# Four GAT layers on a sorted edge list: a new order inside the edge-placement loops, and a bounds check on the row gathers

**Trace summary.** One profiled execution on the slowest core, in us unless ns is written; L12 is line 12 of the kernel. 1 busy time (PEld: TensorE's weight loads), 2 busy tenths in 40 slices (PEclk: granted clock), 3 DMA queues, 4 the chain that ended last, 5 costly groups with the idle time before them and its releaser, 6 DMA issues. The chain is left out here.

```text
span 3886.1 us, 62468 instructions
## 1 busy us (share of the span) xinstructions
PE 2790.2 (72%) x14781; PEld 1867.9 (48%) x14781; DVE 2973.7 (77%) x8256; ACT 1786.7 (46%) x6776; POOL 2437.5 (63%) x2346
## 2 busy tenths in 40 slices
PE   3786777757777755777777548777746677888776
PEld 3564444424454533444444435445533455555555
DVE  8887888857777675767777758888875788888877
ACT  0432333314434443666666424344333566666655
POOL 0784777067777755777776477777732766666622
PEclk9898999956666666666766766676668799988999
DMA  2221121044444423555555145444413877777732
GB/s 70 63 73 53 30 54 36 22 120 140 137 134 139 139 44 111 144 143 152 142 152 119 31 138 140 133 139 139 130 28 136 248 213 203 207 206 206 207 75 67
DMA packets 229353, 472.67 MB, mean 122 GB/s; under 512 B 67882, under 2 KB 119710, under 8 KB 228798
## 3 DMA queue, kind: packets, MB, share of 16 engines
q0 software_dynamic: 116096, 315.14, 30.9%
q1 hardware_dynamic: 112924, 153.66, 12.5%
HBM read 440.49 MB, written 28.11 MB: 121 GB/s over the span
## 5 line engine op out<-in xcount | busy, mean ns | idle before, releaser
L1447 POOL DMA_INDIRECT rows.4<-feats,by_dst_other.1 x464 | 491.7, 1060 | 260.4 <-issue 216.0
L1447 POOL DMA_INDIRECT rows.1<-feats,by_dst_other.1 x464 | 460.7, 993 | 242.6 <-issue 133.2
L1447 POOL DMA_INDIRECT rows.2<-feats,by_dst_other.1 x464 | 463.9, 1000 | 165.8 <-issue 132.8
L414 POOL DMA_INDIRECT by_src_records<-k_rec.1,r_idx.1 x416 | 449.9, 1081 | 174.1 <-issue 121.8
L1447 POOL DMA_INDIRECT rows.3<-feats,by_src_other.1 x440 | 434.7, 988 | 145.1 <-issue 129.8
L1656 ACT ACTIVATE rows.4<-rows.4,xres.1 128x65 f32<-128x65 f32 x1856 | 447.9, 335 | 0.9
L1656 ACT ACTIVATE rows.2<-rows.2,e_prob.2 128x33 f32<-128x33 f32 x1856 | 398.0, 315 | 0.0
L1558 PE MATMUL m_p.3<-rows.3,m_oh.3 128*128 128x260 f32 x880 | 371.7, 571 | 31.1 <-DVE rows.3 L1816 31.0
L1577 PE MATMUL m_p.4<-rows.4,xres.1 128*128 128x264 f32 x1044 | 315.8, 432 | 105.0 <-DVE rows.4 L1816 66.1
L1577 PEld LDWEIGHTS m_p.4<-rows.4,xres.1 128*128 128x128 f32 x1044 | 203.9, 209 | 166.2 <-DVE rows.4 L1816 77.0
L1577 PE MATMUL m_p.1<-rows.1,m_oh.1 128*128 128x260 f32 x522 | 252.0, 588 | 39.9 <-issue 20.2
(11 more groups left out here) (742 smaller groups left out, 6517.7 us busy)
## 6 DMA issues: line engine op xcount, KB each, us to landing
e_line.1<-by_dst_own_row SPq DMA_DIRECT2D x29, 512.0 KB, 4.4
e_line.2<-by_dst_own_row SPq DMA_DIRECT2D x29, 512.0 KB, 4.8
e_line.4<-by_dst_own_row SPq DMA_DIRECT2D x58, 256.0 KB, 5.2
e_line.3<-by_src_own_row SPq DMA_DIRECT2D x27, 512.0 KB, 4.2
r_lows.1<-by_src_low_rows SPq DMA_DIRECT2D x26, 512.0 KB
r_lows.2<-by_dst_low_rows SPq DMA_DIRECT2D x26, 512.0 KB
xres.1<-by_dst_masks SPq DMA_DIRECT2D x232, 48.0 KB
e_mask.2<-by_dst_masks SPq DMA_DIRECT2D x29, 320.0 KB
```

The lines of the kernel that those rows point to most:

```text
L414: pool.indirect_dma_start(out=g.records, out_offset=bass.IndirectOffsetOnAxis(ap=g.idx[:, col:col + 1], axis=0), in_=g.k_rec[:, col, :], i ...
L1447: pool.indirect_dma_start(out=rows[:, s % RING, :], out_offset=None, in_=feats, in_offset=bass.IndirectOffsetOnAxis(ap=g.other[:, s:s + 1] ...
```

**Timings so far.**

| | before |
|---|---|
| median of 3 runs | 3893.34 us |
| the profiled execution, its time / its span | 3888.04 us / 3886.1 us |
| busy over the span: PE, PEld, DVE, ACT, POOL | 72%, 48%, 77%, 46%, 63% |
| 104 to 418 us (source order): busy PE, DVE, ACT, POOL | 232.74, 245.25, 114.27, 213.40 us of 314 |
| 560 to 790 us (destination order, later part): the same | 168.60, 187.10, 75.15, 99.77 us of 230 |
| 790 to 1400 us (gathers of layer 0): the same | 448.24, 422.02, 234.65, 460.65 us of 610 |
| 2996 to 3740 us (gathers of layer 3): the same | 573.76, 628.15, 445.85, 491.69 us of 744 |

**Reference program.**

```python
for layer in (L0, L1, L2, L3):
    h = maximum(layernorm(x), 0)
    # in each layer, per head: f = h @ W
    #   e = leaky_relu(score_src[src] + score_dst[dst]);  p = softmax of e over the edges of one node
    #   out[node] = sum over its edges of p * f[neighbour]
    x = x + layer(h, edges)
```

**Modification.** In the lists of TensorE and ScalarE `count` and `heads` of the next trip move from the end of a trip to the head of the following one. In TensorE's list `look(i)` moves behind the first two pieces of front work and behind `put(i - 1, 2)` and `put(i - 1, 3)`; `put(i, 0)` moves from behind the last quarter and the count to ahead of the third quarter. VectorE's list stays. The gathers of `stream_edges` get a bound (the last row of the feature table, held in a register) and `oob_is_err=True`.

```diff
@@ place_edges, scalar
             heads(0)
             for q in range(4):
                 ranks(0, q)
-            heads(1)
             for i in range(trips):
+                if i < last:
+                    heads(i + 1)
                 front.scalar(act, 4 * i)
                 front.scalar(act, 4 * i + 1)
                 for q in range(4):
@@
                     if i < last:
                         ranks(i + 1, q)
                     low(i + 2, q)
-                if i + 2 < trips:
-                    heads(i + 2)
                 front.scalar(act, 4 * i + 3)
@@ place_edges, tensor
-            count(1)
             for i in range(trips):
-                look(i)
+                if i < last:
+                    count(i + 1)
                 front.tensor(pe, 4 * i)
                 put(i - 1, 2)
                 front.tensor(pe, 4 * i + 1)
                 put(i - 1, 3)
+                look(i)
                 for q in range(4):
                     if q == 2:
                         front.tensor(pe, 4 * i + 2)
                         beside(i)
+                        put(i, 0)
                     if i < last:
                         compare(i + 1, q)
                     across(i + 2, q)
-                if i + 2 < trips:
-                    count(i + 2)
-                put(i, 0)
                 front.tensor(pe, 4 * i + 3)
                 put(i, 1)
@@ stream_edges, gpsimd
+            limit = pool.to_reg(NT - 1)
             for nb in range(NG):
@@
                     pool.indirect_dma_start(out=rows[:, s % RING, :], out_offset=None, in_=feats,
-                                            in_offset=bass.IndirectOffsetOnAxis(ap=g.other[:, s:s + 1], axis=0)).then_inc(rows_in[nb % QS].sem, 16)
+                                            in_offset=bass.IndirectOffsetOnAxis(ap=g.other[:, s:s + 1], axis=0),
+                                            bounds_check=limit, oob_is_err=True).then_inc(rows_in[nb % QS].sem, 16)
```

**Outcome.** The kernel now needs 2.4% more time.

The changed kernel takes 3991.65 us (median of 4, 3986.13 to 3996.74) against 3898.36 us before (4 runs, 3888.04 to 3906.22). The ratio is 1.0241, 95% interval 1.021 to 1.0271: 93 us slower. The profiled execution's span is 3987.1 us against 3886.1, 101.0 us more.

A forecast was written before the change was run, and what follows sets the result against it. VectorE was taken to pace the two placement loops and GpSimd's gathers layers 0 to 2. The likeliest sum was 3893 - 10 + 0 + 0, near 3883 us, 8 in 10 between 3845 and 3925.

The forecast's parts named there:

- The price of the check: Gathers of layers 0 to 2: 25 ns more each, 34 us over 1368, one chance in three; most weight to no difference.
- its own sum with those 25 ns: Whole kernel, strongest way to the slower side: 25 ns on each gather, no net gain in the loops, about 3928 us.
- the gathers pace layers 0 to 2: Layers 0 to 2: 464 gathers start 1.30 us apart on GpSimd, so 463 steps make up the stage.
- Layer 3: Last layer: only partly paced by the issue of gathers; no size given.
- The destination-ordered loop: Placement loop in destination order: about 2.4 us paid for 2.3 us won, nothing net, perhaps -5 to +5 us.
- The source-ordered loop: Placement loop in source order: VectorE waits less for the feature product, more often for the look-up; 10 us net off.

**Why the prediction was wrong.**

**The outcome and its main cause.** The forecast was 3883 us, between 3845 and 3925, and the kernel took 3991.65, 93 us more than before. Run alone, the bounds check on the gathers costs 72.6 us and the new order in the placement loops 20.5 us; together that is 93.1. The bounds check is the main cause. It lengthens each gather on GpSimd, from 953 to 1019 ns at the median with the check alone, and in the first three layers GpSimd's row of gathers sets the pace.

**The price of the check: the step that failed.** The forecast's sum put the check at nothing. Its only price came from the scatter, another indirect DMA that has a check: 978 against 953 ns, 25 ns, or 34 us over 1368 gathers, and even that had one chance in three. It was 66 ns at the median, and 86 ns in the step from start to start in layer 0 (1.384 against 1.298 us). The scatter differs in direction, row size and error mode, so its 25 ns were the sum of several differences. With the check in the scatter's mode (`oob_is_err=False`) the gather took 1006 ns, 53 above the bare one: most of the price comes with the bound, 13 ns with the error mode. A row of another kind of instruction gave neither a price nor a bound. An option that no gather in the trace had called for a wider range; the top of the forecast's, 3925 us, lay even below its own sum with those 25 ns, 3928 us.

The Trainium skill, "DMA: Bandwidth & Descriptors", section "Anatomy of one DMA — SWDGE (gpsimd) path", lists descriptor generation as a small, variable part of a DMA's fixed cost of about 2 us. How the cost of one gather splits is shown by no run here. The traces do show a stream of gathers: at 0.95 us each on GpSimd, with 0.30 us between, their issue is the pace of layers 0 to 2, and 66 ns more on each is seen in the time.

**What of the longer gathers reached the end.** That the gathers pace layers 0 to 2 was right. In the changed kernel the gathers of these layers stretched by 41.2, 29.6 and 36.8 us from first to last start, and VectorE's waits for gathered rows went from 39.3 us over those three layers (13.2, 8.5 and 17.6) to 117.0 (51.9, 16.1 and 49.0). Two reservations hold. Between layers 1 and 2, 21.6 us came back. The traces fit this reading: the consumers of layer 1 ran behind the gathers, so before the change more work was left after the last gather, and a slower GpSimd used up part of that lag. GpSimd's wait at that handover fell by about as much, 60.1 us before and 37.5 us after (first line of the kernel before, second of the changed one; us, times, longest):

```profile
POOL t_row.3 L2114 <- POOLq L1384: 60.1, 1, 60.1
...
POOL t_row.3 L2114 <- POOLq L1382: 37.5, 1, 37.5
```

Layer 3 took no harm, as forecast: its gathers span 718.6 us for 722.8. There GpSimd had gaps of up to 3.9 us between gathers, 216.0 us in all, where layer 0 had 133.2; after the change they were 174.5, so the longer gathers filled the gaps.

**The destination-ordered loop: right in what is won, too small in what is paid.** VectorE waited for TensorE's puts before the change. The forecast weighed a put wait of 2.3 us in a trip against 2.4 us in which VectorE would wait for the look-up (TensorE's read of each edge's place), and called it even. The put wait did go (46.3 to 4.5 us over the loop). But the wait for the look-up was 3.0 us on average (71.0 us in 24 waits, where there had been one of 5.1) and 3.38 us in one settled trip. The term was mis-sized because it held one put and the look-up. In the new list two puts stand there, since the table count at the head of the trip also keeps back the put that was ready, and the end of that count: in that trip 0.42 us until the puts began, 1.56 for both and 1.40 for the look-up. The count of the waits was off too: 2.3 us came from one trip, while the whole loop of 26 trips had only 46.3 us to win, so 2.4 us in each of 24 trips, 58 us, was no even trade. So the loop took 402.2 us for 377.4. The forecast had at most 5 us.

TensorE's clock is part of this. Its mean granted share of the full clock over this loop was 0.97 before, 0.89 in the changed kernel and with the new order alone, and 0.96 with the look-up moved back. How much of the 25 us is due to it is not separated, but it does not carry the cost by itself: in the trip of 3.38 us (664 to 671 us) the granted clock was 1.00, the 2.4 GHz level.

That the place of the look-up is what costs is shown by moving that one step back, directly behind the count, with the count and the early put left in their new places. The kernel then takes 3846.29 us, 71 us less than with the new order alone and 51 us less than before the change. The destination-ordered loop falls to 346.1 us, and TensorE's waits for one-hots ahead of its puts, 44.1 us over 390 to 800 us where the kernel before had 31.9, do no harm that is seen there.

**The source-ordered loop: the exchange came as described, the gain was smaller.** The forecast had VectorE wait less for the first layer's features and more for the look-up, 10 us net off. The first fell by 20 us and the second rose by 20 us; the loop went from 253.8 to 250.8 us, and with the new order alone to 243.8, so one order gave two loops 7 us apart and the gain is known no better than that. With the look-up moved back the loop took 225.9 us.

**What stays open.** Why the check takes 53 ns is not shown; a check whose bound is not in a register was not run. The step in layer 0 grew by 86 ns and the median duration by 66, because some gathers grew by more than the median: the mean duration rose from 993 to 1079 ns, by the same 86. Why those grew by more is not shown.

**What to carry to other kernels.**

Price an option of an instruction on the same instruction, or give it a wide range: 66 ns on each of the 1368 gathers that paced three stages make 90 us, and the check alone cost 73 us. When a step is moved in an in-order list, write out everything that then stands between its input and its consumer, the ready work that another moved step holds back included. A slower producer costs only what exceeds the lag of its consumers, so look also at what is left to do after its last item.

**What the runs showed of the hardware.**

- An indirect gather of 128 rows takes GpSimd 953 ns bare, 1006 ns with a bounds check that skips, and 1019 ns with one that reports an error (medians of layer 0); in the stretch near 1000 us the gap to the next is 0.30 us in all three.
- The Trainium skill, "Perfetto Trace Analysis", section "GPSIMD Engine Instruction", advises timing GpSimd by the spacing of starts and not by the reported duration. For these gathers the two agree once the mean is taken: with the check alone the mean duration in layer 0 rose from 993 to 1079 ns and the step between starts from 1.298 to 1.384 us, 86 ns each, 40 us over 463 steps. The median (66 ns) would have given 31 us.

```profile
L1447 POOL DMA_INDIRECT rows.1<-feats,by_dst_other.1 x464 | 460.7, 993 | 242.6 <-issue 133.2
...
L1448 POOL DMA_INDIRECT rows.1<-feats,by_dst_other.1 x464 | 500.9, 1079 | 240.6 <-issue 133.2
```

These are the rows of the kernel before and of the one with the check alone (us busy, mean ns | us idle before them).
